# The one-hot matrix of places moves from GpSimd to VectorE in a gated attention block with a mixture of experts

### What does this kernel compute?

```python
x = x + jnp.tanh(g_xattn[0]) * _L0_xattn_ref(_layernorm(x), ctx, ctx, mask, ...)   # 16 heads of 8, 64 keys
# then, on the layer norm of x, 2048 tokens of 128:
red = x @ w_red
logits = red @ wg_n.T
gates = jax.nn.softmax(logits, axis=1)
idx = jnp.argmax(gates, axis=1)                      # one of 8 experts for each token
scores = jnp.take_along_axis(gates, idx[:, None], axis=1)
h = jax.nn.gelu(jnp.einsum('td,edf->etf', x, w1) + b1[:, None, :], approximate=False)
y = jnp.einsum('etf,efd->etd', h, w2) + b2[:, None, :]
out = jnp.take_along_axis(y, idx[None, :, None], axis=0)[0] * scores
```

### What does the change do?

VectorE writes `place_hot`, at the end of its routing work of a step and ahead of the layer norm's `x2n`; GpSimd keeps `chunk_token` and waits for the chunk alone. The next tile's slot waits for both matrices.

```diff
 # GpSimd, in each step
                 t = step.tile(-6)
                 if t:
-                    pool.wait_ge(rows_found, t.n + 1)
-                    nc.gpsimd.tensor_scalar(place_hot[:, t.n, :], place_row[:], chunk_rows[:, 0:1], slot_f[:, 0:1],
-                                            ALU.add, ALU.is_equal).then_inc(place_ready, 1)
+                    pool.wait_ge(chunk_found, t.n + 1)
                     nc.gpsimd.tensor_scalar(chunk_token[:, t.n, :], chunk_row[:], chunk_up[:, 0:1], token_under[:, t.n:t.n + 1],
                                             ALU.is_equal, ALU.mult).then_inc(index_ready, 1)
 # VectorE, in each step
                     dve.wait_ge(rank_done, tr.n + 1)
                     if tr.follows(1):
                         dve.wait_ge(index_ready, tr.n)
+                        dve.wait_ge(place_ready, tr.n)
                     nc.vector.tensor_tensor_reduce(out=slot_prod[:], in0=ps_T[:, RANK:RANK + E], in1=onehot[:], scale=1.0,
...
                     dve.wait_ge(top_at_done, tg.n + 1)
                     nc.vector.tensor_scalar(onehot[:], iota_e[:], top_at[:, 0:1], None, ALU.is_equal).then_inc(onehot_done, 1)
 
+                if tr:
+                    dve.wait_ge(rows_found, tr.n + 1)
+                    nc.vector.tensor_scalar(place_hot[:, tr.n, :], place_row[:], chunk_rows[:, 0:1], slot_f[:, 0:1],
+                                            ALU.add, ALU.is_equal).then_inc(place_ready, 1)
                 if t2:
                     dve.wait_ge(rstd2_done, t2.n + 1)
```

### What did one profiled run look like?

The page is one execution under the profiler, slowest core; times in us unless marked ns, Lnnn a source line. Parts: engine busy times, 40 slices in busy tenths (PEclk is TensorE's granted clock), DMA queues, the critical chain, the costliest instruction groups (busy, mean ns, idle before and its releaser), DMA issues.

```text
span 212.9 us, 5059 instructions
## 1 busy us (share of the span) xinstructions
PE 183.9 (86%) x1478; PEld 148.3 (70%) x1478; DVE 131.2 (62%) x561; ACT 103.6 (49%) x329; POOL 130.9 (61%) x215
## 2 busy tenths in 40 slices
PE   0788799999999999999999968837899999999970
PEld 0653296777687777887766857627789998888860
DVE  1534398788899999999888886343234443433210
ACT  2331356666776566866664531310256556554630
POOL 5546953444466786766773558533767777777771
PEclk9999999999999999999999996555899999999995
DMA  3143021122212223212332121000321221211000
GB/s 95 47 130 95 5 63 33 45 52 74 77 39 74 81 71 91 62 55 73 75 77 75 23 79 53 25 16 0 97 80 54 70 63 47 73 53 32 26 25 0
DMA packets 14915, 12.28 MB, mean 58 GB/s; under 512 B 3340, under 2 KB 12049, under 8 KB 14888
## 3 DMA queue, kind: packets, MB, share of 16 engines
q1 hardware_dynamic: 12616, 8.57, 14.7%
q0 software_dynamic: 1840, 3.19, 5.3%
q10 hardware_dynamic: 432, 0.20, 0.4%
HBM read 9.69 MB, written 3.64 MB: 63 GB/s over the span
## 4 chain that ended last, share of the span: by engine, by line
PE 66%; DVE 10%; issue 9%; POOL 6%; POOLq 1%; ACT 1%; DVEq 0%
PE ps_O L982 13%; PE ps_S L937 9%; PE ps_PT L946 6%; PE ps_PT L1097 6%; PE ps_T L1078 4%; POOL out_dram L469 4%; PE ps_QKV L1078 4%; PE ps_PT L873 3%; PE ps_S L909 3%; PE ps_T L1002 2%; PE ps_S L926 2%; PE ps_M L998 2%; PE ps_QKV L887 2%; DVE row_max L720 2%; PE ps_QKV L890 2%
## 5 line engine op out<-in xcount | busy, mean ns | idle before, releaser
L982 PE MATMUL ps_O<-v_st,probsT 128*128 128x108 f32 x256 | 37.3, 281 | 0.5 <-ACT probsT L501 0.5
L501 ACT COPY probsT<-ps_PT 128x512 f32<-128x512 f32 x32 | 18.6, 585 | 34.5 <-PE ps_PT L946 34.5
L982 PEld LDWEIGHTS ps_O<-v_st,probsT 128*128 128x128 f32 x256 | 33.0, 195 | 2.0 <-ACT probsT L501 1.5
L476 POOL DMA_INDIRECT tok<-token_rows,idx x23 | 23.7, 1030 | 12.8 <-DVE idx L819 7.0
L469 POOL DMA_INDIRECT out_dram<-res,idx x23 | 23.4, 1018 | 7.9 <-issue 5.2
L455 POOL TENSOR_SCALAR place_hot<-place_row,chunk_rows,slot_f 128x128 f32<-128x128 f32 x16 | 13.5, 842 | 20.3 <-DVE chunk_rows L754 20.3
L1097 PE MATMUL ps_PT<-w_sb,hidT 128*128 x184 | 25.0, 279 | 0.6 <-issue 0.2
L720 DVE TENSOR_REDUCE row_max<-ps_S 128x8 f32<-128x512 f32 x32 | 20.6, 685 | 6.0 <-PE ps_S L937 5.6
L937 PE MATMUL ps_S<-k_st,qT 32*64 32x256 f32 x256 | 23.0, 432 | 1.4
L380 POOL TENSOR_SCALAR veps<-mv 128x1 f32<-128x1 f32 x32 | 6.1, 190 | 28.7 <-DVE mv L708 17.7
L1097 PEld LDWEIGHTS ps_PT<-w_sb,hidT 128*128 128x128 f32 x184 | 22.3, 191 | 1.9 <-issue 1.8
(11 more groups left out here) (164 smaller groups left out, 396.8 us busy)
## 6 DMA issues: line engine op xcount, KB each, us to landing
w_sb<-in_w_b_dram SPq DMA_DIRECT2D x8, 258.0 KB, 2.8
w_sb<-in_w_dram SPq DMA_DIRECT2D x8, 256.0 KB, 2.8
token_rows<-x_all SPq DMA_DIRECT2D x16, 66.0 KB, 1.6
cT<-in_ctx_T_dram SPq DMA_DIRECT2D x16, 64.0 KB, 1.7
token_rows<-x2n SPq DMA_DIRECT2D x16, 64.0 KB, 1.8
x_all<-in_x_dram SPq DMA_DIRECT2D x1, 768.0 KB, 5.0
tok<-token_rows,idx POOLq DMA_INDIRECT x23, 2.8
out_dram<-res,idx POOLq DMA_INDIRECT x23, 2.3
```

The costliest lines, as they stand in the source:

```text
L476: nc.gpsimd.indirect_dma_start(tok[j.of(RING)][:], None, rows_dram, bass.IndirectOffsetOnAxis(ap=idx[:, j.n:j.n + 1], axis=0), bounds_chec ...
L501: nc.scalar.copy(probsT[:, cols], ps_PT[:, cols]).then_inc(PT_read, 1)
L982: ins = nc.tensor.matmul(ps_O[:, r * VW:(r + REPEATS) * VW], probsT[:, r * P:r * P + P], v_st[:, tp.n, r * VW:r * VW + VW].unsqueeze(1).to ...
```

### How long did it take before?

| | us |
|---|---|
| median of 3 runs | 214.32 |
| lowest and highest | 213.62, 214.8 |
| profiled execution, its own time | 215.21 |
| profiled execution, span of the trace | 212.9 |
| TensorE busy | 183.9 (86% of the span) |
| VectorE busy | 131.2 (62%) |
| GpSimd busy | 130.9 (61%) |
| ScalarE busy | 103.6 (49%) |

### What happened to the run time?

New time over old: 1.0206, so slower.

| | before | after |
|---|---|---|
| median, us | 214.27 (4 runs) | 219.24 (4 runs) |
| lowest and highest | 213.62, 214.8 | 216.63, 219.46 |
| profiled execution, its own time | 215.21 | 219.46 |
| profiled execution, span of the trace | 212.9 | 217.6 |

The kernel became slower: the ratio is 1.0206, with a 95% interval from 1.0124 to 1.0288. VectorE is busy for 142.2 us in place of 131.2, GpSimd for 118.5 in place of 130.9. The four runs of the kernel after differ among themselves, and so does their mean granted clock of TensorE: 0.946 to 0.953 in the three longer runs, 0.969 in the one of 216.63 us. Why it differs from run to run is not shown.

The account below looks back on a forecast made before the run. Full steps were taken as bound by TensorE and VectorE handing over work, the drain by a chain through GpSimd. 214.32 - 1.75 (drain) + 0.1 (full steps) gave 212.6 us, range 211.6 to 214.0.

Parts of the forecast that it names:

- GpSimd has time to spare in the full steps: Full steps of the attention pipeline: GpSimd has time to spare, so the 0.8 us taken from it there buys nothing.
- VectorE's added operation fills the 0.34 us in which it waited for TensorE: Full steps: one more 128x128 operation, its nearest relative taking 0.33 us, about fills VectorE's 0.34 us wait for weighted values.
- The term of 0.1 us: Full steps: time counted as lost over all steps through VectorE's added operation, 0.1 us.
- the drain gives 1.75 us: Drain, last two tiles: taking one matrix from GpSimd's chain saves 0.75 us and 1.0 us, together 1.75 us.
- 1.0 had been forecast: Drain, tile 15: from slot to table product 1.40 us in place of 2.39, so the product starts 1.0 us earlier.
- 0.75 had been: Drain, tile 14's writes: the slot of tile 15 starts at about 138.05 us in place of 138.79, 0.75 us earlier.
- VectorE's routing with `place_hot` behind it: Drain: VectorE's own routing of tile 15, then place_hot, holds tile 15's slot after the change, to about 138.05 us.
- all behind the table follows in a chain: Behind the drain: the plan, the 66 products and the experts follow in a chain, so the 1.75 us reach the end.
- at worst, the added operation costs VectorE 0.55 us: Strongest opposing case, some 11 full steps: 0.2 us beyond the gap in each, 2.2 us lost, time 214.8 us.

### Why was the prediction wrong?

The main cause of the measured loss, 214.27 to 219.24 us, is a collision of GpSimd with VectorE, and not the operation that VectorE was given. With `place_hot` gone from GpSimd, its next large operation, `k_st`, the spreading of the keys (1.04 us), starts earlier and runs together with VectorE's layer norms. `x2n` goes from 0.33 to 1.11 us and `xn` from 0.33 to 0.49, and a full step from 6.53 to about 7.3 us. With `k_st` held back until the layer norms were done, and nothing else altered, the changed kernel took 210.27 us, 1.8% less than the kernel before (213.94 us beside it).

- **That GpSimd has time to spare in the full steps, so that the 0.8 us taken from it change nothing there.** This is the step that failed. GpSimd was indeed not what the steps waited for, but its load decided when `k_st` ran, and the prediction did not ask what follows on GpSimd when an operation ahead goes. The kernel before with `k_st` alone moved to the earlier place took 215.95 us, against 213.94: `xn` rose to 1.06 us with no work added to VectorE. When GpSimd was given back a write of `place_hot` in the full steps, one that nothing reads, `k_st` again came behind the layer norms, and the changed kernel took 211.03 us.
- **That VectorE's added operation fills the 0.34 us in which it waited for TensorE, and costs 0.1 us over all steps.** With `k_st` held back this holds: `place_hot` takes 0.35 us, and seven full steps take 45.73 us with it, as they did without it. In the changed kernel as it stands these steps took 51.73 us. The term of 0.1 us should have been 6.4 us with the four steps behind them. Some 0.66 us of that go with the clock: one of the seven steps was that much longer than its neighbours, and in it TensorE's granted clock was at about half (0.55 and 0.60 in the windows from 88 to 92 us). The other 5.7 us are the collision; with `k_st` held back no stretch ahead of the drain was more than 0.2 us longer than before the change.
- **That the drain gives 1.75 us.** It gave 1.62 us in the profiled executions: 0.97 us between the last tile's slot and its table product, where 1.0 had been forecast, and 0.83 us between the slots of the last two tiles, where 0.75 had been; the part ahead of these became 0.19 us longer. What then held the last slot was not VectorE's routing with `place_hot` behind it, as forecast, but TensorE's rank product, for which VectorE waited 0.20 us at a granted clock of 0.50. The forecast was read from a trace whose drain was at that clock from 130 us on. Where the clock was higher, the gain was larger. With the collision gone the changed kernel came 3.67 us below the kernel before (213.94 to 210.27), where the forecast's terms add up to 1.65 us, and in its profiled execution the clock in the drain was at 0.96 on average, in place of 0.63. Between two drains that both had 0.88 on average, one with each way of writing `place_hot`, the difference was 2.22 us (16.01 to 13.79), and up to 0.33 us of that may be a wait of another kind. How the extra gain divides between the split and the clock stays open.
- **That all behind the table follows in a chain.** It does: from the reading of the table to the end it took 70.67 us before and 70.65 after.
- **That, at worst, the added operation costs VectorE 0.55 us, 0.2 us more than its gap holds, which gives 214.8 us.** The operation takes 0.35 us. The loss came by another way, and was almost four times as large in each step: 0.77 us, against 0.2.

The trace of the kernel before showed the collision at a place where it cost little. In an early step, before any routing, `xn` ran into `k_st`:

```profile
36.03 1.04 POOL L393 TENSOR_TENSOR k_st<-kT,own_head 128x512 f32<-128x512 f32 x1 [1.08 <-ACT qT L516]
36.50 0.65 DVE L784 TENSOR_SCALAR xn_sb<-x_all,mv,rstd 128x128 f32<-128x128 f32 x1
```

Its 0.65 us, twice the usual 0.33, end 0.08 us behind `k_st`. The mean of `xn` over all steps, 423 ns against 344 ns for `x2n`, hid it. The Trainium skill, SBUF — State Buffer, section "Who interferes with whom", says that VectorE and GpSimd share a pair of ports into SBUF, that a `tensor_scalar` of VectorE in a mode with two ports contends for it, and that the instruction that comes first keeps the pair while the other fully blocks. For `k_st` against `x2n` and `xn` the traces agree: 1.11 us for an operation of 0.33 when it starts 0.01 us behind `k_st`, and 0.34 us when it starts 0.17 us ahead of it (with `k_st` moved earlier in the kernel before). Whether these operations run in that mode no run here shows.

### What carries over to other kernels?

Before taking work from an engine that is off the chain, write down what it does next, when that will now run, and which operation of another engine it will then meet. Compare the least and the greatest duration of one operation at one shape: where they differ, look in the timeline at what ran beside the long ones. If a move makes two operations collide, hold the later-needed one back with a wait; here, with a granted clock that was also higher in the drain, the kernel went from 219.24 us to 210.27.

### What did the runs show of the hardware?

- In these kernels it mattered which GpSimd operation ran, not only that one ran. `x2n` took 0.33 us under GpSimd's `tensor_scalar` for `place_hot`, which had begun 0.38 us earlier and took 0.86, but 1.11 us under the `tensor_tensor` for `k_st`, and 0.52 us in steps where it met the smaller `tensor_tensor` of 0.46 us (L434). Here the measurement differs from the Trainium skill, SBUF — State Buffer, section "Who interferes with whom", by which, when the two contend, the instruction that comes first has the ports for its whole length: `place_hot` came first and did not hold `x2n`. The pair of reciprocals that opens a step, which reads PSUM, took 0.54 us under `k_st` and 0.54 or 0.53 elsewhere.
- TensorE's granted clock in the drain was at the lower level (0.50, 1.2 GHz) in some executions and at the higher (1.00, 2.4 GHz) in others: from 130 to 135 us it was 0.50 in the kernel before and 1.00 in the changed kernel with `k_st` held back. TensorE had been busy for 3.30 and 3.27 of the 5 us ahead of it. What decides it stays open.
